# A recommendation tower on one core: one more field looked up by matmul, moves by ScalarE and VectorE, tile 2's layers ahead of the last products, the last tile moved half by half

## The chip, the core and the metric

The kernel runs on one core of a Trainium2 chip. A core has TensorE (matmuls; results go to the accumulator memory PSUM), ScalarE and VectorE (element-wise work; called ACT and DVE in the profile), GpSimd (POOL; here it issues gathers) and SyncE (SP; here it issues plain DMAs). The metric is the device time of one execution in microseconds (us), less is better.

## What is computed

For 512 samples there are 26 ids each, one for each embedding table, and a dense vector of 128 numbers. `ids` has 26 columns; table 3 has 125000 rows, the others between 1000 and 12500.

```python
e = jnp.stack([tbl_0[ids[:, 0]], ..., tbl_25[ids[:, 25]]], axis=1)      # 512 x 26 x 128
combined = jnp.concatenate([dense_output[:, None, :], e], axis=1)       # 27 fields
interactions = jnp.einsum('bfd,bgd->bfg', combined, combined)
iu, ju = jnp.triu_indices(27, k=1)                                      # 351 pairs
z = jnp.concatenate([dense_output, interactions[:, iu, ju]], axis=1)
h = jnp.concatenate([z, r_dense_output], axis=1)                        # 607 columns
h = jnp.maximum(h @ W_top1 + b_top1, 0.0)                               # 512
h = jnp.maximum(h @ W_top2 + b_top2, 0.0)                               # 256
y = h @ W_top3                                                          # 1
```

## The kernel before

The batch is cut into four tiles of 128 samples (t = 0 to 3). Field 0 is the dense vector, fields 1 to 26 are the embeddings. `CT` holds every field of every sample with the 128 dimensions on the partitions. There are three stages.

**Look-ups.** Seven fields whose tables have 1000 rows (`ONEHOT`) are not gathered. Their whole table is loaded (`tab`, 125 partitions of 8 rows) and multiplied by a one-hot matrix of the ids (`look_up`). Each number of the table is split into a `high` part (ScalarE) and a `low` part (VectorE, L666), so every table costs 8 products with `high` and 8 with `low` of 512 columns. VectorE makes most of the one-hot matrix (L658), ScalarE its last two slices (`KA = 2`). ScalarE copies the found rows of all four tiles to `CT` (`rows_found`). `spread_ids` puts the ids of a later table on all partitions. `FIRST_GROUPS` says ahead of which look-up tile 0's gathered groups are transposed.

**Gathers.** The other 19 fields of a tile are gathered by GpSimd, one indirect DMA for each field and tile (L270), in six groups (`GROUPS`). A group's rows are turned by TensorE (`transposes`, L324) into one of two PSUM tiles `pT`, and ScalarE or VectorE (`BY_ACT`) copies them into `CT` (`evacuate_group`). With only two `pT` tiles, a group waits for the copy of the group two before. Rows have two buffers, so the gathers of tile t wait for the transposes of tile t - 2.

**Tiles.** `products(t)` makes the interactions of each sample by a 128x32 by 128x27 product (L366), in two sets of 64 samples (`SETS`), each in its own PSUM bank. ScalarE copies the columns 13 to 26 of a set (`base_columns`) to `MG`, and VectorE lays columns 0 to 12 over it by a mask (`merge`, L616). Then `MG` is moved to `Z`, where layer 1 can read the pairs along the partitions: 16 pieces, from quadrant s of the partitions to quadrant j. For tiles 0 and 1 (`BY_DMA = 2`) the sync queue does this by 16 DMAs once both sets are merged (L243); for tiles 2 and 3 ScalarE and VectorE do it set by set (`move`), VectorE for tile 2 with a two-input maximum (`copy_one_port`) and for tile 3 with a plain copy. Layer 1 has four blocks; each is one dense product (L371) and products with the pairs (L381). Layer 2 (L394) and layer 3 (L402) follow with relus between them (`hidden1`, `hidden2`), and `result` copies the scores to `y`. All of a tile but the last accumulates in `pH`, a single buffer, so layer 1 of a tile waits for `y` of the tile before; layer 1 of the last tile has blocks of its own (`last_blocks`).

Each engine's program is written out in order by hand, and the engines wait on semaphores alone. TensorE's order behind the look-ups is: products(0), transposes of tile 1, products(1), then layers of tiles 0 and 1 with tile 2's transposes between them, products(2), layer 1 of tile 2, the rest of tile 3's transposes, products(3), layers 2 and 3 of tile 2, and the layers of tile 3. Sync's queue loads ids, tables and the weights (60 pieces for the pairs' weights `w1z`), then moves tiles 0 and 1, then stores `y`.

Of the kernel before, what the change touches and what calls it, by code (L numbers as in the profile page):

```python
# [19 lines left out]
ONEHOT = [1, 13, 18, 20, 23, 24, 26]  # L20
NOH = len(ONEHOT)
PT = 125
ROWS = {1: 1000, 13: 1000, 18: 1000, 20: 1000, 23: 1000, 24: 1000, 26: 1000}
# [9 lines left out]
GROUPS = [[2, 3, 4], [5, 6, 7, 8], [9, 10, 11, 12], [14, 15, 16, 17], [19, 21], [22, 25]]  # L33
# [43 lines left out]
def dlrm_tower(nc, dense, ids, ids_by_table, tables, w1, b1, w2, b2, w3, out):  # L77
# [3 lines left out]
    with ctx:  # L81
# [25 lines left out]
        w1s = sb("w1s", [P, HID1])  # L107
# [29 lines left out]
        last_blocks = [pS[:, 0, 0:P], pT[0][:, 0, :], pS[:, 1, 0:P], pT[1][:, 0, :]]  # L137
# [44 lines left out]
        z_in = [sem(f"z_in{t}") for t in range(BY_DMA)]  # L182
# [17 lines left out]
        def _(sp):  # L200
# [36 lines left out]
            sp.wait_ge(z_zero, 2)  # L237
# [47 lines left out]
        def move_merged(copy, quadrants, t, r, done):  # L285
            q0 = r * PER_SET
            for s in quadrants:
                for j in range(QUADS):
                    n = min(KZ, BLOCKS - KZ * j)
                    dst = Z[t % 2][PAD * j:PAD * j + FIELDS, s, 0:n, q0:q0 + PER_SET]  # L290
                    last = copy(dst, MG[t % 2][of_quadrant(s), KZ * j:KZ * j + n, q0:q0 + PER_SET])
            last.then_inc(done, 1)
# [15 lines left out]
        def _(pe):  # L308
# [77 lines left out]
            def layer2(t):  # L386
# [3 lines left out]
                for k0, ready in ((0, h1_dve), (2, h1_act)):  # L390
                    pe.wait_ge(ready, t + 1)
                    for m in range(M2):
                        for k in (k0, k0 + 1):
                            last = nc.tensor.matmul(pH[m][:, 2, :], w2_sb[:, k, m * P:(m + 1) * P], h1[t % 2][:, k, :],  # L394
# [352 lines left out]
```

## Time and profile before

| | us |
|---|---|
| median of 3 runs (lowest, highest) | 125.8 (125.27, 127.47) |
| the profiled execution | 124.36 |
| its span | 122.6 |
| TensorE busy with matmuls, with weight loads | 96.2, 78.1 |
| VectorE busy | 62.3 |
| ScalarE busy | 57.5 |
| GpSimd busy | 74.3 |

The span is the time from the first to the last instruction in the trace; the rest of the execution's own time lies around it. The profile counts an engine as busy while it executes. The mean granted clock of TensorE over the span is 0.916 of full speed. The chain of waits is followed back from the last instruction: at each step to what released it.

### The profile page before, as it was taken

Reading aid. Unit: us, or ns where it says so; the run is one execution under the profiler, and the core shown is the slowest. Engines: PE = TensorE matmul, PEld = TensorE weight load, DVE = VectorE, ACT = ScalarE, POOL = GpSimd, SP = SyncE. Lnnn points to the kernel's source line nnn. Section 1 sums busy time; section 2 is a strip of 40 time slices with the busy share of each in tenths; the row PEclk is TensorE's granted clock in tenths of the full one; section 3 lists DMA queues with packets and bytes.
Section 4 is the critical chain, followed back from the end, with each engine's and each line's share of the span. In section 5 each row is a group of like instructions: output and inputs, shape, how many; then the busy total and the mean of one; then the engine's idle time right before and its main releaser. Section 6 shows DMA issues by size and latency. Waiting matters only on the chain.

```text
span 122.6 us, 3516 instructions
## 1 busy us (share of the span) xinstructions
PE 96.2 (78%) x1480; PEld 78.1 (64%) x1480; DVE 62.3 (51%) x121; ACT 57.5 (47%) x104; POOL 74.3 (61%) x87
## 2 busy tenths in 40 slices
PE   4959999999999876439669877996343985699793
PEld 4637677686688565318659737875333984596790
DVE  5889999999999801610171050112168133155211
ACT  4497999799899221620110510232179024166121
POOL 4678787777877877878787777778787840000000
PEclk9999999999999999955579999999997699559999
DMA  3999999785494221323222331212121210000000
GB/s 56 232 237 223 215 201 178 197 224 140 121 319 96 64 71 48 79 65 85 70 70 67 78 78 46 64 43 68 44 70 43 70 43 0 5 5 0 0 0 1
DMA packets 8571, 11.39 MB, mean 93 GB/s; under 512 B 4096, under 2 KB 5888, under 8 KB 8544
## 3 DMA queue, kind: packets, MB, share of 16 engines
q1 hardware_dynamic: 6124, 6.19, 21.6%
q0 software_dynamic: 2432, 4.99, 15.6%
q8 instruction: 11, 0.18, 0.6%
q14 instruction: 4, 0.03, 0.1%
HBM read 10.70 MB, written 0.00 MB: 87 GB/s over the span
## 4 chain that ended last, share of the span: by engine, by line
PE 31%; POOL 30%; issue 16%; SPq 8%; ACT 6%; DMA 5%; DVE 3%; POOLq 0%
POOL rows L270 30%; PE pS L366 10%; PE pS L381 9%; SPq L243 8%; PE pS L394 6%; ACT Z L485 3%; PE pT L324 2%; DMA rows<-in_tbl_dram,ids_sb 2%; DMA ids_sb<-in_ids_dram 2%; ACT CT L485 2%; PE pT L381 1%; DMA Z<-MG 1%; PE pS L371 1%; DVE Z L603 1%; PE pS L402 1%
## 5 line engine op out<-in xcount | busy, mean ns | idle before, releaser
L270 POOL DMA_INDIRECT rows<-in_tbl_dram,ids_sb x76 | 73.0, 961 | 24.3 <-issue 22.2
L658 DVE TENSOR_TENSOR onehot<-row_f,pS 125x1536 fp32r<-125x1536 f32 x14 | 23.9, 1746 | 0.6 <-PE pS L333 0.6
L366 PE MATMUL pS<-CT 128*32 128x27 f32 x1024 | 15.4, 212 | 9.2 <-issue 5.2
L381 PE MATMUL pS<-Z,w1z 128*128 128x128 f32 x112 | 16.5, 294 | 7.1 <-ACT Z L485 3.7
L366 PEld LDWEIGHTS pS<-CT 128*32 128x32 f32 x1024 | 13.5, 128 | 12.0 <-issue 9.9
L381 PEld LDWEIGHTS pS<-Z,w1z 128*128 128x128 f32 x112 | 14.9, 207 | 7.9 <-DVE Z L607 3.8
L346 PE MATMUL pS<-onehot,high 125*128 125x512 f32 x56 | 16.0, 432 | 0.4 <-ACT high L485 0.4
L616 DVE COPY_PREDICATED MG<-mask,pS 128x208 f32<-128x208 int32 x8 | 3.0, 381 | 25.9 <-ACT MG L485 23.1
L324 PE MATMUL pT<-ident,rows 128*128 128x128 f32 x76 | 12.5, 291 | 3.9 <-DVE CT L603 2.5
L346 PE MATMUL pS<-onehot,low 125*128 125x512 f32 x56 | 14.0, 393 | 0.0
L485 ACT COPY CT<-pT 128x512 f32<-128x512 f32 (+1 forms) x12 | 11.1, 926 | 5.8 <-PE pT L324 5.8
L346 PEld LDWEIGHTS pS<-onehot,high 125*128 125x128 f32 x56 | 11.0, 208 | 3.3 <-ACT high L485 0.8
L324 PEld LDWEIGHTS pT<-ident,rows 128*128 128x128 f32 x76 | 8.5, 145 | 7.2 <-issue 4.2
L529 ACT ACTIVATE h<-pS,b_sb 128x128 f32<-128x128 f32 x7 | 2.2, 364 | 23.0 <-PE pS L381 18.8
L485 ACT COPY MG<-pS 128x224 f32<-128x224 f32 x8 | 2.8, 345 | 21.0 <-PE pS L366 21.0
L603 DVE COPY CT<-pT 128x384 f32<-128x384 f32 (+2 forms) x12 | 10.0, 833 | 4.7 <-PE pT L324 4.6
L346 PEld LDWEIGHTS pS<-onehot,low 125*128 125x128 f32 x56 | 10.4, 188 | 2.4 <-DVE low L666 0.2
L666 DVE TENSOR_TENSOR low<-tab,high 125x256 fp32r<-125x256 f32 x28 | 10.0, 417 | 0.4 <-ACT high L485 0.4
L394 PE MATMUL pS<-h,w_sb 128*128 128x128 f32 x64 | 9.4, 307 | 0.8 <-ACT h L529 0.8
L394 PEld LDWEIGHTS pS<-h,w_sb 128*128 128x128 f32 x64 | 8.7, 218 | 1.3 <-issue 0.8
L503 ACT ACTIVATE away<-pS,row_f 125x512 f32<-125x512 f32 x14 | 8.8, 682 | 1.5 <-PE pS L336 1.5
L485 ACT COPY CT<-pS 128x512 f32<-128x512 f32 x7 | 7.5, 1073 | 3.4 <-PE pS L346 2.8
(47 smaller groups left out, 83.6 us busy)
## 6 DMA issues: line engine op xcount, KB each, us to landing
tab<-in_tbl_dram SPq DMA_DIRECT2D x7, 480.0 KB
rows<-in_tbl_dram,ids_sb POOLq DMA_INDIRECT x76, 2.8
w1x<-in_W_top_dram SPq DMA_DIRECT2D x2, 256.0 KB, 6.2
w_sb<-in_W_top_dram SPq DMA_DIRECT2D x1, 512.0 KB, 10.6
Z<-MG SPq DMA_DIRECT2D x24, 16.0 KB
w1z<-in_W_top_dram SPq DMA_DIRECT2D x14, 26.0 KB
dense_sb<-in_r_dense_output_dram SPq DMA_DIRECT2D x1, 256.0 KB, 4.6
w1z<-in_W_top_dram SPq DMA_DIRECT2D x16, 4.0 KB
```

The source lines that it names most:

```text
L243: sp.dma_start(Z[t % 2][PAD * j:PAD * (j + 1), s, 0:n, :], MG[t % 2][PAD * s:PAD * (s + 1), KZ * j:KZ * j + n, :]).then_inc(z_in[t], 16)
L270: pool.indirect_dma_start(out=rows[t % 2][:, PLACE[f], :], out_offset=None, in_=tables[f - 1][:, :], in_offset=bass.IndirectOffsetOnAxis(a ...
L324: last = nc.tensor.transpose(pT[i % 2][:, n, :], rows[t % 2][:, PLACE[f], :], ident[:, :])
L346: last = nc.tensor.matmul(pF[i % 2], part[:, i % 2, k * DIM:(k + 1) * DIM], onehot[:, i % 2, k, :], start=(part is high and k == 0), stop= ...
L366: last = nc.tensor.matmul(gram_bank(t, r)[PAD * s:PAD * (s + 1), :, q], sample, sample[:, 0:FIELDS], start=True, stop=True)
L381: last = nc.tensor.matmul(layer1_block(t, m), w1z[:, k, m * P:(m + 1) * P], Z[t % 2][:, :, k, :], start=False, stop=(k == KZ - 1))
L394: last = nc.tensor.matmul(pH[m][:, 2, :], w2_sb[:, k, m * P:(m + 1) * P], h1[t % 2][:, k, :], start=(k == 0), stop=(k == M1 - 1))
L485: return nc.scalar.copy(dst, src)
L503: last = nc.scalar.activation(away[:, a, :], pJ[i % 2][0:PT, :], ACT.Abs, bias=rows_of(i)[:, k:k + 1], scale=-1.0)
L603: return nc.vector.tensor_copy(dst, src)
L658: nc.vector.tensor_tensor(onehot[:, i % 2, ks, :], rows_of(i)[:, ks, None].to_broadcast(shape), pI[i % 2][0:PT, None, :].to_broadcast(shap ...
L666: last = nc.vector.tensor_tensor(low[:, i % 2, cols], tab[:, i % TABS, cols], high[:, i % 2, cols].bitcast(fp32), ALU.subtract)
```

## The change

Field 21, whose table has 1250 rows, joins the looked-up fields (fourth of now eight), with ten slices of 125 rows; the last two groups of gathers are then one of three fields, `[19, 22, 25]`, so a tile has five groups and 18 gathers. The sixteen DMAs for each of tiles 0 and 1 go; ScalarE and VectorE move every tile, tiles 0 to 2 in pieces over both sets at once (27x128 elements, the last piece of each quadrant 27x64), the last tile set by set. TensorE takes layer 1 of tiles 0 and 1 ahead of tile 2's transposes that stood before them, and layers 2 and 3 of tile 2 as well as the dense products of the last tile ahead of products(3). ScalarE's and VectorE's orders follow. For tile 3 the PSUM places of the layer blocks change. The sum of the two dense weight blocks is written over the first (`w1s`). The 60 pieces of `w1z` are spread behind four tables instead of three.

```diff
-ONEHOT = [1, 13, 18, 20, 23, 24, 26]
+ONEHOT = [1, 13, 18, 21, 20, 23, 24, 26]
-GROUPS = [[2, 3, 4], [5, 6, 7, 8], [9, 10, 11, 12], [14, 15, 16, 17], [19, 21], [22, 25]]
+GROUPS = [[2, 3, 4], [5, 6, 7, 8], [9, 10, 11, 12], [14, 15, 16, 17], [19, 22, 25]]
-FIRST_GROUPS = {2: (0,), 3: (1,), 4: (2,), 5: (3,), 6: (4, 5)}
-BY_ACT = (False, True, False, True, False, True)
-BY_DMA = 2
+FIRST_GROUPS = {2: (0,), 3: (1,), 4: (2,), 5: (3,), 6: (4,)}
+BY_ACT = (False, True, False, True, False)
...
-        last_blocks = [pS[:, 0, 0:P], pT[0][:, 0, :], pS[:, 1, 0:P], pT[1][:, 0, :]]
+        last_blocks = [pS[:, i, 0:P] for i in (0, 4, 1, 5)]
+        def layer2_block(t, m):
+            return pT[m][:, 2, :] if t == TILES - 1 else pH[m][:, 2, :]
+        def layer3_row(t):
+            return pT[0][0:1, 3, :] if t == TILES - 1 else pY
...
-            for t in range(BY_DMA):
-                sp.wait_ge(merged, SETS * (t + 1))
-                for s in range(QUADS):
-                    for j in range(QUADS):
-                        n = min(KZ, BLOCKS - KZ * j)
-                        sp.dma_start(Z[t % 2][PAD * j:PAD * (j + 1), s, 0:n, :],
-                                     MG[t % 2][PAD * s:PAD * (s + 1), KZ * j:KZ * j + n, :]).then_inc(z_in[t], 16)
...
+        def moves_done(t):
+            return t + 1 if t < TILES - 1 else TILES - 1 + SETS
...
             def layer1_pairs(t, m):
-                if t < BY_DMA:
-                    pe.wait_ge(z_in[t], 16 * QUADS * QUADS)
-                else:
-                    pe.wait_ge(z_dve, SETS * (t - BY_DMA + 1))
-                    pe.wait_ge(z_act, SETS * (t - BY_DMA + 1))
+                pe.wait_ge(z_dve, moves_done(t))
+                pe.wait_ge(z_act, moves_done(t))
...
             products(1)
-            transposes(2, 0)
             layer1(0)
+            transposes(2, 0)
             transposes(2, 1)
             layer2(0)
             layer3(0)
+            layer1(1)
             transposes(2, 2)
-            layer1(1)
             transposes(2, 3)
             layer2(1)
             layer3(1)
-            for g in range(4, NG):
-                transposes(2, g)
+            transposes(2, 4)
             products(2)
             transposes(3, 0)
             transposes(3, 1)
             layer1(2)
-            for g in range(2, NG):
-                transposes(3, g)
-            products(3)
+            transposes(3, 2)
             layer2(2)
+            transposes(3, 3)
             layer3(2)
+            transposes(3, 4)
             pe.wait_ge(merged, SETS * t)
+            pe.wait_ge(y_ready, t)
             for m in range(M1):
                 layer1_dense(t, m)
+            products(t)
             for m in range(M1):
                 layer1_pairs(t, m)
-            pe.wait_ge(y_ready, t)
             layer2(t)
             layer3(t)
...
             base_columns(0, 0)
             base_columns(0, 1)
             groups(1, range(NG))
+            move(0, 0, 1)
             base_columns(1, 0)
             base_columns(1, 1)
+            move(1, 0, 1)
             hidden1(0)
...
-            base_columns(3, 0)
-            base_columns(3, 1)
-            move(3, 0)
             hidden2(2)
-            t = TILES - 1
-            move(t, 1)
-            hidden1(t)
-            hidden2(t)
+            groups(3, (3, 4))
+            for r in range(SETS):
+                base_columns(3, r)
+                move(3, r, r)
+            hidden1(3)
+            hidden2(3)
```

TensorE's order from the first transposes of tile 3 on. A row is a line of the code, the operation, the tiles and the shape, with the count behind it. `CT` as an operand marks products, `Z,w1z` the pairs of layer 1, `xT` its dense part, `h` layers 2 and 3. Before:

```order
L366 MATMUL pS<-CT 32x27 x128
L324 MATMUL pT<-ident,rows 128x128 x7
L371 MATMUL pS<-xT,w1s 128x128
L381 MATMUL pS<-Z,w1z 128x128 x4
...
L324 MATMUL pT<-ident,rows 128x128 x12
L366 MATMUL pS<-CT 32x27 x128
L394 MATMUL pS<-h_0,w_sb 128x128 x8
L402 MATMUL pS<-h,w_sb 1x128 x2
L371 MATMUL pS<-xT,w1s 128x128
L371 MATMUL pT<-xT,w1s 128x128
```

The same stretch with the change:

```order
L378 MATMUL pS<-Z,w1z 128x128 x4
L324 MATMUL pT<-ident,rows 128x128 x4
L391 MATMUL pS<-h_0,w_sb 128x128 x8
L324 MATMUL pT<-ident,rows 128x128 x4
L399 MATMUL pS<-h,w_sb 1x128 x2
L324 MATMUL pT<-ident,rows 128x128 x3
L371 MATMUL pS<-xT,w1x 128x128 x4
L366 MATMUL pS<-CT 32x27 x128
L378 MATMUL pS<-Z,w1z 128x128 x16
L391 MATMUL pT<-h_1,w_sb 128x128 x8
```

Layers 2 and 3 of tile 2 and the four dense products of tile 3 moved from behind the last products to ahead of them; the pairs now follow the products directly.

VectorE's order in the look-ups, at the new table and at the last two, with the change:

```order
L656 TENSOR_TENSOR onehot<-row_f,pS 125x1536
L656 TENSOR_TENSOR onehot<-row_f,pS 125x2560
L664 TENSOR_TENSOR low<-tab,high 125x320 x4
...
L656 TENSOR_TENSOR onehot<-row_f,pS 125x1536 x2
L664 TENSOR_TENSOR low<-tab,high 125x256 x4
L599 COPY CT<-pT 128x3x4x32
L656 TENSOR_TENSOR onehot<-row_f,pS 125x1536 x2
L664 TENSOR_TENSOR low<-tab,high 125x256 x4
```

The new table's second one-hot piece has five slices and its `low` parts 320 columns; the copy of the last group stands ahead of the last table, where it stood behind it.

## Rows read from the trace of the kernel before

**Rows 1.** Page, part 2: TensorE's granted clock in tenths, 40 slices of the span.
```profile
PEclk9999999999999999955579999999997699559999
```
**Rows 2.** Chain of waits: start us, us, what ended last there.
```profile
51.25 2.50 DMA rows<-in_tbl_dram,ids_sb
...
61.83 0.39 DVE MG L616
...
72.58 1.72 DMA Z<-MG
```
**Rows 3.** Page part 5, gathers; then GpSimd's timeline: start us, us, instruction.
```profile
L270 POOL DMA_INDIRECT rows<-in_tbl_dram,ids_sb x76 | 73.0, 961 | 24.3 <-issue 22.2
...
98.67 0.94 POOL L270 DMA_INDIRECT rows<-in_tbl_dram,ids_sb  x1 [0.30 <-issue]
```
**Rows 4.** VectorE's timeline in the look-ups; last row by form: busy us, mean ns.
```profile
10.11 3.41 DVE L658 TENSOR_TENSOR onehot<-row_f,pS 125x1536 fp32r<-125x1536 f32 x2
13.44 1.43 DVE L666 TENSOR_TENSOR low<-tab,high 125x256 fp32r<-125x256 f32 x4
14.78 3.41 DVE L658 TENSOR_TENSOR onehot<-row_f,pS 125x1536 fp32r<-125x1536 f32 x2
...
38.71 1.42 DVE L666 TENSOR_TENSOR low<-tab,high 125x256 fp32r<-125x256 f32 x4
...
L603 DVE COPY CT<-pT 128x384 f32<-128x384 f32 x4 | 3.3, 828 | 0.2 <-PE pT L324 0.2
```
**Rows 5.** ScalarE's timeline, tiles 2 and 3.
```profile
89.89 3.93 ACT L485 COPY Z<-MG 27x64 f32<-27x64 f32 x16
...
108.29 0.34 ACT L485 COPY MG<-pS 128x224 f32<-128x224 f32 x1 [2.90 <-PE pS L366]
```
**Rows 6.** TensorE's timeline from the first product: start us, us, instructions.
```profile
43.40 2.78 PE L366 MATMUL pS<-CT 128*32 128x27 f32 x184 [1.10 <-ACT CT L485]
...
55.25 3.26 PE L366 MATMUL pS<-CT 128*32 128x27 f32 x162 [0.77 <-ACT CT L485]
...
74.35 1.16 PE L381 MATMUL pS<-Z,w1z 128*128 128x128 f32 x8 [1.65 <-DMA Z<-MG]
...
77.80 1.06 PE L381 MATMUL pS<-Z,w1z 128*128 128x128 f32 x8
...
83.99 1.96 PE L366 MATMUL pS<-CT 128*32 128x27 f32 x145 [0.94 <-ACT CT L485]
...
93.97 2.05 PE L381 MATMUL pS<-Z,w1z 128*128 128x128 f32 x8 [3.66 <-ACT Z L485]
...
98.87 1.06 PE L381 MATMUL pS<-Z,w1z 128*128 128x128 f32 x8
99.76 1.04 PE L324 MATMUL pT<-ident,rows 128*128 128x128 f32 x8
...
103.35 2.71 PE L366 MATMUL pS<-CT 128*32 128x27 f32 x208 [0.88 <-ACT CT L485]
...
108.15 3.27 PE L394 MATMUL pS<-h,w_sb 128*128 128x128 f32 x16
...
114.09 1.16 PE L381 MATMUL pS<-Z,w1z 128*128 128x128 f32 x8 [0.75 <-DVE Z L603]
...
117.77 2.04 PE L394 MATMUL pS<-h,w_sb 128*128 128x128 f32 x16
```
**Rows 7.** Groups by form, the move's copies: busy us, mean ns, idle before.
```profile
L485 ACT COPY Z<-MG 27x64 f32<-27x64 f32 x24 | 5.8, 241 | 0.3
...
L607 DVE TENSOR_TENSOR Z<-MG 27x64 f32<-27x64 f32 x12 | 2.6, 220 | 0.2
...
L485 ACT COPY Z<-MG 27x32 f32<-27x32 f32 x8 | 1.7, 213 | 0.1
```
**Rows 8.** Stretches: each engine's busy us, then PEclk (granted clock), DMA.
```profile
94.00:95.00 1.00, 1.00 (x5) 1.00 (x6) 0.63 (x1) 0.91 (x1) 0.70 (x2) 0.50 0.23 66
```
**Rows 9.** VectorE's timeline, the last result.
```profile
120.68 0.28 DVE L640 COPY y<-pS 1x128 f32<-1x128 f32 x1 [0.93 <-PE pS L402]
```

More of the change, by code:

```diff
@@ L181, in dlrm_tower @@
         z_zero = sem("z_zero")
-        z_in = [sem(f"z_in{t}") for t in range(BY_DMA)]
         z_dve = sem("z_dve")
@@ L283, in merged_columns, with move_merged @@
             return MG[t % 2][:, 0:n, r * PER_SET:(r + 1) * PER_SET]
-        def move_merged(copy, quadrants, t, r, done):
-            q0 = r * PER_SET
+        def moves_done(t):
+            return t + 1 if t < TILES - 1 else TILES - 1 + SETS
+        def move_merged(copy, quadrants, t, samples, done):
             for s in quadrants:
@@ L401, in layer3 @@
                     pe.wait_ge(ready, t + 1)
-                    last = nc.tensor.matmul(pY, w3_sb[:, k:k + 1], h2[:, k, :], start=(k == 0), stop=(k == M2 - 1))
+                    last = nc.tensor.matmul(layer3_row(t), w3_sb[:, k:k + 1], h2[:, k, :], start=(k == 0), stop=(k == M2 - 1))
                 last.then_inc(y_ps, 1)
@@ L512, in base_columns, with move @@
                 act.wait_ge(gram, SETS * t + r + 1)
-                if t >= BY_DMA:
-                    act.wait_ge(z_in[t - BY_DMA], 16 * QUADS * QUADS)
+                if t >= 2:
+                    act.wait_ge(z_dve, moves_done(t - 2))
                 copy(merged_columns(t, r, BLOCKS), gram_bank(t, r)[:, SHIFT:FIELDS, :]).then_inc(copied, 1)
-            def move(t, r):
-                act.wait_ge(merged, SETS * t + r + 1)
-                act.wait_ge(h1_ps, 2 * (t - 1))
-                move_merged(copy, BY_ENGINE[0], t, r, z_act)
+            def move(t, first, last):
+                act.wait_ge(merged, SETS * t + last + 1)
+                if t >= 2:
+                    act.wait_ge(h1_ps, 2 * (t - 1))
+                move_merged(copy, BY_ENGINE[0], t, slice(first * PER_SET, (last + 1) * PER_SET), z_act)
             def hidden1(t):
@@ L616, in merge, with move @@
                 nc.vector.copy_predicated(merged_columns(t, r, SHIFT), keep, gram_bank(t, r)[:, 0:SHIFT, :]).then_inc(merged, 1)
-            def move(t, r):
-                dve.wait_ge(merged, SETS * t + r + 1)
-                dve.wait_ge(h1_ps, 2 * (t - 1))
-                move_merged(copy if t == TILES - 1 else copy_one_port, BY_ENGINE[1], t, r, z_dve)
+            def move(t, first, last):
+                dve.wait_ge(merged, SETS * t + last + 1)
+                if t >= 2:
+                    dve.wait_ge(h1_ps, 2 * (t - 1))
+                move_merged(copy if t == TILES - 1 else copy_one_port, BY_ENGINE[1], t,
+                            slice(first * PER_SET, (last + 1) * PER_SET), z_dve)
             def hidden1(t):
@@ L690, in _ @@
             groups(1, range(NG))
+            move(0, 0, 1)
+            pad(2)
+            pad(3)
             merge(1, 0)
             merge(1, 1)
-            pad(2)
-            pad(3)
-            groups(2, (0,))
+            move(1, 0, 1)
             hidden1(0)
-            groups(2, (1,))
+            groups(2, (0, 1))
             hidden2(0)
             result(0)
-            groups(2, (2,))
             hidden1(1)
-            groups(2, (3,))
+            groups(2, (2, 3))
             hidden2(1)
             result(1)
-            groups(2, range(4, NG))
+            groups(2, (4,))
             merge(2, 0)
             merge(2, 1)
-            move(2, 0)
-            move(2, 1)
+            move(2, 0, 1)
             groups(3, (0, 1))
             hidden1(2)
-            groups(3, range(2, NG))
-            merge(3, 0)
-            merge(3, 1)
-            move(3, 0)
+            groups(3, (2,))
             hidden2(2)
+            groups(3, (3,))
             result(2)
-            move(3, 1)
-            t = TILES - 1
-            hidden1(t)
-            hidden2(t)
-            result(t)
+            groups(3, (4,))
+            for r in range(SETS):
+                merge(3, r)
+                move(3, r, r)
+            hidden1(3)
+            hidden2(3)
+            result(3)
 _INS = (["r_dense_output", "ids", "ids_by_table"] + [f"tbl_{i}" for i in range(TABLES)]
```

32 lines of the change are left out of this document (14 added, 18 removed).

## The prediction

> **What bounds the kernel now.** I read the page's slices first: TensorE's granted clock is at its upper level (9 in the row, 2.4 GHz) through the look-ups, and falls to half three times behind them [rows 1]. The chain of waits comes second. Up to 50 us it consists of GpSimd's gathers; then one gather lands 2.50 us after the last one of tile 1 is out, and later the chain goes from the merge of tile 1's second half (61.83) through sixteen DMAs on the sync queue to the last landing at 72.58 + 1.72 = 74.30 [rows 2]. GpSimd issues 76 gathers of 961 ns and never rests; the last begins at 98.67 [rows 3]. So for tiles 1 and 3 gathers are late, and for tile 1 the move by DMA. The reader should see, third, that the look-ups are a full stage of their own: VectorE goes from one table to the next in 14.78 - 10.11 = 4.67 us without a pause and ends its last `low` at 38.71 + 1.42 = 40.13 [rows 4]; the last products with that `low` and ScalarE's copy of the field follow, and the first product of tile 0 begins at 43.40 [rows 6]. Nothing in that stage waits for GpSimd.
>
> **The change part by part.** All times are against this execution's span, 122.6 us.
>
> *One more look-up, with 1250 rows.* A table of 1000 rows has two one-hot pieces of three slices on VectorE, 13.44 - 10.11 = 3.33 us together, and four parts of `low`, 14.78 - 13.44 = 1.34 us [rows 4]. Field 21 has ten slices: three, then five, so 3.33 x 8/6 = 4.4 us, and `low` 1.34 x 10/8 = 1.7 us: 6.1 us. Group 4 now has three fields; its copy takes 828 ns [rows 4] in place of a two-field one, and it stands before the last `low`, which was not so before: +0.8 us on the way, while the copy behind it goes. Since VectorE had no slack, the last `low` ends 6.1 + 0.8 = 6.9 us later; a little of the fixed cost per instruction scales less, so I take **+6.6 us**: products of tile 0 at 50.0. Ends for this term: TensorE keeps VectorE's pace, 16 products and two spreads in 4.67 us, so if it alone set the stage its 20 more would take 4.67 x 20/16 = 5.8 us; 6.9 is the other end.
>
> *Four gathers fewer.* 4 x 1.25 us (961 ns and 0.3 us between two), so GpSimd ends 5.0 us earlier, at about 94.6 [rows 3]. Tile 1's last rows land near 51.2, while the products of tile 0 still run, so the wait for them goes. From the first product to tile 1's second merge took 61.83 - 43.40 = 18.4 us [rows 2, 6]; without the landing wait and one evacuation it is about 1.6 us less. Products of tile 1 start at 60.2 and end at 66.1 (before: 55.25 and about 61.3). They ran at half clock then; I keep that.
>
> *Moves of tiles 0 and 1 by ScalarE and VectorE.* The DMA wait (61.83 to 74.30) is gone. In its place each engine makes 8 copies per tile: six of 27x128, two of 27x64. The rows have 213 ns for 32 elements, 241 for 64 on ScalarE, 220 for 64 on VectorE [rows 7]; extended by the same 28 ns per 32 elements a copy of 128 is about 0.30 us (ends: 0.24, no growth, and 0.48, in proportion). 6 x 0.30 + 2 x 0.24 = 2.3 us per tile and engine. Tile 0's lie beside the transposes and first products of tile 1, tile 1's beside layer 1 of tile 0 (4.7 us), so they cost nothing on the path; at 0.48 they still fit.
>
> *TensorE's middle stretch.* Behind products(1) nothing waits long any more, so the stretch is TensorE's own: layer 1 of a tile takes 77.80 + 1.06 - 74.35 = 4.5 us behind its first dense block, which adds 0.2 (four blocks of pairs alone take 117.77 - 114.09 = 3.7, so a dense one has (4.5 - 3.7)/4); layer 2 to the result takes 120.68 + 0.28 - 117.77 = 3.2; eight transposes take 1.04 [rows 6, 9]. Layer 1 (4.7), 7 transposes (0.9), layers 2 and 3 (3.2), layer 1 (4.7), 8 transposes (1.0), layers 2 and 3 (3.2), 3 transposes with their copy (0.4 + 0.8): 18.9 us, so tile 2's products start at 85.0. Layer 1 of tile 0 now starts where the clock is still half: 0 to 1.5 us (the surcharge below), I take 0.6: **85.6, where it was 83.99**. The 5.0 us that GpSimd saves and the 10 us of DMA wait are thus spent: the look-up costs 6.6, and work of tiles 0 and 1 that lay in the waits still has to be done.
>
> *Tile 2's move.* From products(2) to the first pairs of layer 1 took 93.97 - 83.99 = 10.0 us [rows 6], of which 3.93 were ScalarE's sixteen copies from 89.89 [rows 5]. Eight wide ones take 2.3, but start after the second merge (0.4 later): 10.0 - 1.6 + 0.4 = 8.8 us. One pause inside these products was longer than in the other tiles, so 8.8 may be 8.4; I take 8.6: pairs at 94.2.
>
> *Layer 1 of tile 2.* It took 98.87 + 1.06 - 93.97 = 5.96 us, against 4.5 at full clock: the clock stood at 0.50 when it began [rows 6, 8]. Half clock for one stretch thus costs 1.5 us. TensorE now idles about 2.3 us instead of 3.66 before it. I keep most of it: 5.8 us, ending at 100.0 (before 99.93).
>
> *Layers 2 and 3 of tile 2 ahead of the last products.* They delay the products: four transposes beside the relu (0.7), layer 2 (2.0), four transposes (0.5), layer 3 (0.4), three transposes (0.4), four dense blocks (0.9) and a hand-over make 5.0 us. Products(3) starts at 105.0, where it was 103.35 [rows 6]. The 3.27 us of layer 2 behind the products go.
>
> *Last tile half by half.* Second half's products are done 108.29 - 103.35 = 4.94 us after the start [rows 5, 6]. The first half is moved meanwhile (1.9 us: 6 x 0.24 and 2 x 0.21). Then one base copy (0.34) and one merge (0.39) [rows 2, 5], one move (1.9) and three hand-overs (0.1 together), with up to 0.4 because ScalarE is still in the first move: 8.1 us from products to pairs, where it was 114.09 - 103.35 = 10.74. Pairs at 113.1. From the pairs to the span's end were 122.6 - 114.09 = 8.5 us [rows 6], so 121.6 at full clock.
>
> *The clock there.* Before, layer 3 and the dense blocks left only 0.75 us idle ahead of the pairs [rows 6]. Now TensorE idles from the end of products(3) to the pairs, 113.1 - 110.0 = about 3 us. The two nearest rows are 0.75 us (clock full) and 3.66 us (clock half) [rows 1, 6, 8]. The price lies between 0 and 1.5 us, with more in a rival. It is nearer to the long one; I take 0.8. Sum: **122.4, that is 0.2 us under 122.6**.
>
> The page "TensorE: Matmul & The Clock Gate" of the Trainium skill, section "HAM oscillation — how this bites in real kernels", describes a kernel in which each burst of matmuls behind a wait starts cold, and it speaks against the new order of the last tile. By that rule the last pairs start at half clock, and with the row's surcharge the sum would be 123.1 instead of 122.4.
>
> Of the execution's own time: it took 124.36 us, 1.76 outside the span; the median of the three runs is 125.8. I add the difference to the median: 125.8 - 0.2 = **125.6 us**. Two per cent, what a measurement of this kernel can tell from no change, are 2.5 us.
>
> **The rivals.**
> 1. *The clock holds.* Layer 1 of tile 0 and 2 and the last pairs run at 2.4 GHz: 0.6 + 1.3 + 0.8 = 2.7 us less, and products(1) up to 1 us less. For it: the idle stretches of tiles 1 and 2 shrink. Against: around 52 and 104 us the clock fell although TensorE was at work for a good part of both slices [rows 1]. 122 to 123.3 us; chance 0.20, of it 0.12 under -2%.
> 2. *Slower: half clock through the whole last tile.* Place: the pairs and layer 2 behind the 3 us idle. At half, eight passes take 2.05 us and not 1.16, and layer 2 took 3.27 and not 2.04 [rows 6]. The 3.7 us of pairs (114.09 to 117.77) double and layer 2 gains 1.2: +4.9, less the 0.8 counted, so +4 on 125.6 = 129.6. It decides from 2.7 us upward (2.5 + 0.2), about six tenths of it. For it: the idle gap is new, and once down the clock stayed down over two products stages (5555, 559999). Against: tile 2's layer 1 got it back within the stage. Wide copies in proportion to their size (0.48 us) would lean the same way, +1.1 us in tile 2. 0.18.
> 3. *GpSimd remains the bound and the look-up is not on the path.* Then the whole last tile moves up by 5.0 us: 120.8. For it: gathers are 30% of the chain. Against: VectorE and TensorE had no pause in the look-ups, and tile 3's last transposes now come at 104, some 7 us after their rows have landed. 0.08.
>
> **How the numbers follow.** Forecast 0.54, rivals 0.20, 0.18, 0.08. Faster by over 2%: 0.12 + 0.08 = 0.20. Slower: 0.18. Within: 0.62. The forecast's own range is 124.3 to 127.3 (look-up term 5.8 to 6.9; clock prices 0 to 1.5). The range of 8 in 10 goes to 122.2, which takes in the clock's rival, and to 129.2, which takes in most of the slow one: outside are 0.08 and about 0.09.
>
> **What would show it.** The first products should start near 50.0 us in the timeline of TensorE (rather than 49.2 if TensorE bounds the look-ups); GpSimd's last gather begin near 93.7; no row of the sync queue between the weights and `y`; products of tile 2 near 85.6; wide copies near 0.30 us in the groups by form; pairs of the last tile near 113; the clock's slice under them decides between forecast and the first two rivals. The prediction is wrong if the products of tile 0 start before 48 or after 51.5, or if a wait for data appears in the middle stretch.

## The result: 3.9% slower

The changed kernel took 130.51 us (median of 4 runs, 129.34 to 130.83) against 125.56 us (125.27 to 127.47) of the kernel before: a ratio of 1.0385, interval 1.030 to 1.047. Forecast were 125.6 us and a range up to 129.2. The profiled execution took 130.44 us, its span 128.6, so the span grew by 6.0 us over the 122.6 on which the sum was made. Ratios here, and further down, compare undisturbed executions alone, so that a ratio need not be the quotient of two medians; where too few of those were left there is none.

The page of the changed kernel: the span, then busy us with shares and counts, the granted clock in 40 slices, and the queue that brings the engines' code:

```profile
span 128.6 us, 3551 instructions
...
PE 104.2 (81%) x1498; PEld 84.8 (66%) x1498; DVE 72.6 (56%) x136; ACT 63.1 (49%) x113; POOL 72.3 (56%) x84
...
PEclk9999999999999999999558999998555599995589
...
q8 instruction: 12, 0.20, 0.6%
```

The clock fell three times as before [rows 1]. The second fall now lasts four slices, and the third lies under the last pairs, where it had come back before. TensorE's timeline at the places that the prediction named (start us, us, instruction, count, then the idle time ahead of it and what ended it):

```profile
51.22 2.58 PE L366 MATMUL pS<-CT 128*32 128x27 f32 x163 [1.10 <-ACT CT L482]
...
61.31 2.18 PE L366 MATMUL pS<-CT 128*32 128x27 f32 x142 [0.98 <-DVE CT L599]
64.88 1.96 PE L366 MATMUL pS<-CT 128*32 128x27 f32 x114 [1.39 <-issue]
...
86.61 1.73 PE L366 MATMUL pS<-CT 128*32 128x27 f32 x123 [1.09 <-DVE CT L599]
90.26 2.03 PE L366 MATMUL pS<-CT 128*32 128x27 f32 x128 [1.92 <-issue]
94.26 0.32 PE L366 MATMUL pS<-CT 128*32 128x27 f32 x5 [1.97 <-issue]
...
97.89 2.05 PE L378 MATMUL pS<-Z,w1z 128*128 128x128 f32 x8 [1.20 <-ACT Z L482]
...
103.61 1.06 PE L378 MATMUL pS<-Z,w1z 128*128 128x128 f32 x8
...
109.98 1.53 PE L366 MATMUL pS<-CT 128*32 128x27 f32 x158
113.55 1.03 PE L366 MATMUL pS<-CT 128*32 128x27 f32 x98 [2.04 <-issue]
117.50 6.51 PE L378 MATMUL pS<-Z,w1z 128*128 128x128 f32 x32 [2.93 <-ACT Z L482]
123.85 2.04 PE L391 MATMUL pT<-h,w_sb 128*128 128x128 f32 x16
```

Read against [rows 6]: tile 0's products start at 51.22 where they started at 43.40; from there to tile 2's products it is 35.4 us where it was 40.6; the products of tile 2 stop twice, 1.92 and 1.97 us, with nothing that the profile shows to wait for ("issue"), and the second stop is five products ahead of the end; the pairs of tile 2 start at 97.89 (before 93.97) and end at 104.67 (99.93); the last pairs start at 117.50 (114.09), take 6.51 us (3.7), and follow 2.93 us of idle time.

| stage | before, us | after, us | difference | forecast |
|---|---|---|---|---|
| to the first products | 43.40 | 51.22 | +7.8 | +6.6 |
| to tile 2's products | 40.6 | 35.4 | -5.2 | -5.0 |
| products of tile 2 to its pairs | 10.0 | 11.3 | +1.3 | -1.4 |
| layer 1 of tile 2 | 6.0 | 6.8 | +0.8 | -0.2 |
| from there to tile 3's products | 3.4 | 5.3 | +1.9 | +1.6 |
| tile 3's products to its pairs | 10.7 | 7.5 | -3.2 | -2.6 |
| pairs to the end | 8.5 | 11.1 | +2.6 | +0.8 |
| sum | 122.6 | 128.6 | +6.0 | -0.2 |

Three stages behind the look-ups came within 0.6 us. Nine tenths of the miss of 6.2 us lie in three other stages: tile 2's move (2.7), its layer 1 (1.0) and the end (1.8); the look-ups add 1.2, and the three near ones take 0.5 off. Of the 2.7 us, 1.97 are the second stop; another 0.7 lies in the products themselves, which took 4.1 us without their stops where they took 3.4, since the granted clock was down from 89 us on.

The copies of the moves, by form (busy us, mean ns), and then GpSimd's last gather in its timeline:

```profile
L482 ACT COPY Z<-MG 27x128 f32<-27x128 f32 x18 | 5.3, 295 | 1.1 <-DVE MG L612 0.9
...
L603 DVE TENSOR_TENSOR Z<-MG 27x128 f32<-27x128 f32 x18 | 5.1, 281 | 0.3
```

```profile
95.35 0.94 POOL L267 DMA_INDIRECT rows<-in_tbl_dram,ids_sb  x1 [0.30 <-issue]
```

295 and 281 ns for 128 elements, where 0.30 us was taken from [rows 7]. The last gather starts at 95.35 us, 3.3 us earlier than before and not 5.0, as the 72 gathers took 985 ns in the mean instead of 961; nothing waits for it: TensorE turns its rows at 108.3.

### The profile page after: what moved, and what is told of

It reads as the page before. It is cut to its first block, busy times and chain, and to the rows that moved or that the text cites. A ratio compares the mean times of both kernels' runs of the same rounds, so it can differ in the third digit from the quotient of the medians.

```text
span 128.6 us, 3551 instructions
## 1 busy us (share of the span) xinstructions
PE 104.2 (81%) x1498; PEld 84.8 (66%) x1498; DVE 72.6 (56%) x136; ACT 63.1 (49%) x113; POOL 72.3 (56%) x84
## 4 chain that ended last, share of the span: by engine, by line
PE 56%; DVE 18%; issue 15%; ACT 9%; POOL 1%; POOLq 0%; ACTq 0%
PE pS L378 15%; PE pS L366 11%; PE pS L346 11%; DVE onehot L656 9%; PE pS L391 5%; DVE low L664 4%; PE pS L371 4%; PE pT L324 4%; ACT Z L482 3%; DVE CT L599 3%; PE pT L404 2%; PE pT L391 1%; PE pS L333 1%; PE pS L399 1%; ACT away L500 1%
## 5 line engine op out<-in xcount | busy, mean ns | idle before, releaser
L656 DVE TENSOR_TENSOR onehot<-row_f,pS 125x1536 fp32r<-125x1536 f32 (+1 forms) x16 | 28.4, 1814 | 1.1 <-PE pS L333 1.1
L378 PE MATMUL pS<-Z,w1z 128*128 128x128 f32 x128 | 21.8, 333 | 4.1 <-ACT Z L482 4.1
L378 PEld LDWEIGHTS pS<-Z,w1z 128*128 128x128 f32 x128 | 20.7, 249 | 4.5 <-DVE Z L599 3.0
L366 PEld LDWEIGHTS pS<-CT 128*32 128x32 f32 x1024 | 12.7, 124 | 14.2 <-issue 12.4
L346 PE MATMUL pS<-onehot,high 125*128 125x512 f32 x66 | 19.3, 436 | 1.2 <-DVE onehot L656 0.6
L346 PE MATMUL pS<-onehot,low 125*128 125x512 f32 x66 | 17.5, 410 | 0.0
L599 DVE COPY CT<-pT 128x384 f32<-128x384 f32 (+1 forms) x12 | 11.0, 913 | 8.8 <-PE pT L324 8.8
L664 DVE TENSOR_TENSOR low<-tab,high 125x256 fp32r<-125x256 f32 (+1 forms) x32 | 11.7, 427 | 0.4 <-ACT high L482 0.4
L482 ACT COPY Z<-MG 27x128 f32<-27x128 f32 (+2 forms) x40 | 10.5, 263 | 2.2 <-DVE MG L612 1.8
L482 ACT COPY CT<-pT 128x512 f32<-128x512 f32 x8 | 8.7, 1084 | 2.1 <-PE pT L324 2.0
L482 ACT CAST high<-tab 125x1024 fp32r<-125x1024 f32 (+1 forms) x8 | 8.7, 1089 | 0.4 <-DMA tab<-in_tbl_dram 0.4
```

The lines of the kernel that those rows point to most:

```text
L346: last = nc.tensor.matmul(pF[i % 2], part[:, i % 2, k * DIM:(k + 1) * DIM], onehot[:, i % 2, k, :], start=(part is high and k == 0), stop= ...
L366: last = nc.tensor.matmul(gram_bank(t, r)[PAD * s:PAD * (s + 1), :, q], sample, sample[:, 0:FIELDS], start=True, stop=True)
L378: last = nc.tensor.matmul(layer1_block(t, m), w1z[:, k, m * P:(m + 1) * P], Z[t % 2][:, :, k, :], start=False, stop=(k == KZ - 1))
L482: return nc.scalar.copy(dst, src)
L599: return nc.vector.tensor_copy(dst, src)
L656: nc.vector.tensor_tensor(onehot[:, i % 2, ks, :], rows_of(i)[:, ks, None].to_broadcast(shape), pI[i % 2][0:PT, None, :].to_broadcast(shap ...
```

## Experiments

**Where the pauses come from.** Of the two stops in products(2) one was in the sum, inside the 10.0 us that this stage took before; the second was not. The kernel before had this one:

```profile
87.79 1.39 PE L366 MATMUL pS<-CT 128*32 128x27 f32 x111 [1.84 <-issue]
```

The instruction queue of the changed kernel's page moved 12 packets and 0.20 MB, some 16 KB each. From 87 to 89 us, ahead of the end of the first stop, the queues show one such packet:

```profile
q8 instruction: 1, 0.02, 4.1%
```

and the same row answers for 91 to 93 us, with 4.3% for its share; the stops end at 90.26 and 94.26. In finer stretches these two packets start at 87.6 and 91.4 us, and three more at 52.3, 62.5 and 111.1 us: each of the five stops in this trace ends 2.3 to 2.9 us after the start of such a packet. The other seven packets pass without a stop in the timeline. The page "Runtime: NRT & Kernel Launch" of the Trainium skill, section "Instruction fetch mechanics", says that an engine's code is refilled in blocks of 16 KiB, 256 instructions, and that crossing a border is mostly hidden. The packet size agrees with this trace (0.20 MB in 12); "mostly hidden" holds for those seven, but not for the five in the products, where 256 instructions, 128 loads and 128 products, are used up in some 2 us and each stop takes 0.94 to 2.04 us. So a theory F: stops lie at borders of such blocks, which are 128 products apart, and code that comes ahead moves them. Its rival, theory G, takes the stops for chance or for contention with the gathers.

Run warm1, the code shorter by 16 instructions:

```diff
-WARM_UP = 5
+WARM_UP = 1
```

> The changed kernel with one warm-up matmul instead of five, so 16 instructions fewer ahead of everything else on TensorE (each of the four fp32 warm-ups is two loads and two products in the trace). Theory F (code blocks): the pauses inside the products come from TensorE's code, which the instruction queue brings in pieces of 16384 bytes; each pause ends 2.4 to 2.8 us after such a piece is asked for, and in the products of tile 2 the third border lies five products ahead of the end, so there are two pauses (1.92 and 1.97 us). With 16 instructions fewer that border falls behind the products: one pause there, tile 2's second set done about 2.0 us earlier, the whole 1.5 to 2.2 us faster than the changed kernel. Rival theory G: the pauses come from contention with the gathers and lie where they lie by chance: two pauses of about 2 us stay in products(2), time within 0.5 us of the changed kernel (130.5).

Measured: 126.87 us, ratio 1.005 (0.9995 to 1.011), span 125.0. TensorE in tile 2's products and behind:

```profile
85.96 1.99 PE L366 MATMUL pS<-CT 128*32 128x27 f32 x131 [1.09 <-DVE CT L599]
89.95 2.01 PE L366 MATMUL pS<-CT 128*32 128x27 f32 x125 [2.01 <-issue]
91.90 0.69 PE L324 MATMUL pT<-ident,rows 128*128 128x128 f32 x2
93.51 1.22 PE L324 MATMUL pT<-ident,rows 128*128 128x128 f32 x5 [0.92 <-issue]
```

The first border moved by exactly eight products, from 123 to 131. The second moved from 251 to two transposes beyond the 256 products. The stop there remains (0.92 us) but the moves go on beside it, and the pairs of tile 2 start at 95.43 instead of 97.89. The gain was more than the stop's 2 us: the first products were 0.3 us earlier, and layer 1 of tile 2 took 5.9 us instead of 6.8, with the full clock back one block of pairs earlier.

Run warm9, the code longer by 16 instructions (`WARM_UP = 9`).

> The control to it: nine warm-up matmuls, 16 instructions more. Theory F: the third border falls about eight products further ahead of the end of products(2), so both pauses stay there, the second followed by about 13 products instead of 5; time as the changed kernel, 130.5, up to 1 us more for the longer warm-up. Rival G: the pauses vary without order. A third view, that the warm-up itself holds the clock up, expects this kernel faster than the changed one by up to 1 us in the first look-up and one warm-up slower.

Measured: 129.88 us, ratio 1.028 (1.020 to 1.036), span 128.7.

```profile
52.30 2.48 PE L366 MATMUL pS<-CT 128*32 128x27 f32 x155 [1.10 <-ACT CT L482]
...
89.56 3.96 PE L366 MATMUL pS<-CT 128*32 128x27 f32 x243 [1.09 <-DVE CT L599]
94.74 0.32 PE L366 MATMUL pS<-CT 128*32 128x27 f32 x13 [1.22 <-issue]
```

The second border stands at 243, as forecast, but the first, at 115, cost nothing, which was not expected: 1.22 us of stop in all, where it should have been as the changed kernel. What ate the gain lies ahead: nine warm-ups end at 5.9 us, the first products are 1.1 us later, and by tile 2's products the lag has grown to 2.95 us. So a border near the start of the products can be hidden. Its packet starts at 88.6 us here, while TensorE still waits for the last copy (the products start at 89.56); in the changed kernel it starts at 87.6, 1.0 us behind the products' start. The third view, of a warm-up that pays, is refuted: the first eight products with `high` took 3.78 us with one, five and nine warm-ups.

Run shiftmid leaves the start alone and takes the same 16 instructions into the wait ahead of products(1):

```diff
+            for _ in range(4):
+                nc.tensor.matmul(pS[:, 2, 0:P], ident[:, :], ident[:, :], start=True, stop=True)
             products(1)
```

> A cleaner test of theory F (code borders), which leaves the start alone: the changed kernel with four filler products (16 instructions) in the 0.98 us in which TensorE waits ahead of the products of tile 1. The borders in products(2) move from behind product 123 and 251 to about 115 and 243. The first then lies near enough to the stage's start that its code is asked for while TensorE still waits for the last copy, as in the kernel with nine warm-ups, so one pause of 1.9 us goes and one near product 243 stays. Expected: products(2) 5.4 to 6.2 us instead of 8.0, span 126 to 127.3 (the changed kernel had 128.6), the first products still at 51.2. Rival G (pauses by chance or by contention): products(2) takes 7 to 8 us and the time equals that of the changed kernel in the same session.

Measured: 128.72 us, ratio 1.023 (1.014 to 1.032), span of the profiled one 129.2 (four others had 126.6 to 127.5).

```profile
68.74 0.50 PE L378 MATMUL pS<-Z,w1z 128*128 128x128 f32 x3
70.95 0.72 PE L378 MATMUL pS<-Z,w1z 128*128 128x128 f32 x5 [1.71 <-issue]
...
89.12 3.71 PE L366 MATMUL pS<-CT 128*32 128x27 f32 x243 [1.09 <-DVE CT L601]
94.57 0.32 PE L366 MATMUL pS<-CT 128*32 128x27 f32 x13 [1.74 <-issue]
```

One stop in products(2), at 243, 5.8 us from the first product to the last instead of 8.0: as forecast. The packet of the border at 115 starts at 88.7 us, again ahead of the products. But the same shift brought a border close behind the products of tile 1, and layer 1 of tile 0 now stops for 1.71 us after three products with pairs, where it had run through. The borders are a resource to be placed over the whole program, and moving one moves all.

Run after2 is the changed kernel again, timed beside shiftmid.

> The changed kernel once more, as it is, beside the two others on one chip: ratio 1.03 to 1.047 again, two pauses of 1.6 to 2.0 us in the products of tile 2, the last near product 251, and pairs of the last tile over 6 us. If its products(2) have one pause here or its time falls near 127, the price of the code borders was chance.

Measured: 130.43 us (127.96 to 132.16; a ratio was not given). Its trace has the same two stops behind the same products:

```profile
86.63 1.65 PE L366 MATMUL pS<-CT 128*32 128x27 f32 x123 [1.09 <-DVE CT L599]
90.27 2.15 PE L366 MATMUL pS<-CT 128*32 128x27 f32 x128 [1.99 <-issue]
94.27 0.32 PE L366 MATMUL pS<-CT 128*32 128x27 f32 x5 [1.85 <-issue]
```

As to the place of the stops theory G falls: wherever code was put in or taken out ahead, the counts in front of the stops moved by that many products, and in the repeat they did not move. As to their price the repeat is less clear: one of its four executions took 127.96 us, less than any of shiftmid (128.44), and it is not the one traced. How long one stop takes does vary, from 1.57 to 1.97 us for the last one over three traces of the same code ahead.

**The cold pairs.** Run fill3 keeps TensorE at work in its last idle stretch:

```diff
             products(t)
+            for _ in range(12):
+                nc.tensor.matmul(pT[0][:, 0, :], ident[:, :], ident[:, :], start=True, stop=True)
             for m in range(M1):
                 layer1_pairs(t, m)
```

> The changed kernel with twelve filler products (identity by identity, into a PSUM block that nobody reads) between the last tile's products and its pairs, where TensorE idled 2.93 us; 12 x 0.22 = 2.7 us of work at full clock. Theory C (clock): the 6.51 us of the last 16 products with pairs fall to about 3.7 us, the granted clock there is 1.00, and the time falls by 2.5 us to about 128.0. Rival: the pairs are slow for another reason (operands in Z just written by two engines, PSUM banks), they still take over 6 us, and the fillers cost 0 to 0.3 us on top.

Measured: 127.44 us (125.80 to 130.55; without a ratio), span 125.6 against 128.6.

```profile
114.15 2.94 PE L475 MATMUL pT<-ident 128*128 128x128 f32 x24
117.16 3.81 PE L378 MATMUL pS<-Z,w1z 128*128 128x128 f32 x32
120.80 2.04 PE L391 MATMUL pT<-h,w_sb 128*128 128x128 f32 x16
```

The pairs take 3.81 us and layer 2 starts 3.1 us earlier than in the changed kernel. Theory C, the clock, holds, and the rival falls: same operands, same banks, same copies ahead of them, other clock. In all six traces with the gap of 2.93 us the pairs took 6.0 to 6.7 us, in the three with fillers 3.81.

Run warm1fill3 has both mends.

> The changed kernel with both mends at once: one warm-up instead of five (code borders moved) and twelve filler products ahead of the last pairs. Theory F + C, two independent prices: the border's 3.6 us (128.6 to 125.0 in the profiled spans) and the cold pairs' 6.01 - 3.8 = 2.2 us add up, span near 122.8, time 0.975 to 0.995 of the kernel before. Rival: they overlap (whoever mends the one gets part of the other, since both work on the clock), span near 125, ratio about 1.005. In either case the eighth look-up stays paid: first products near 51 us.

Measured: 126.17 us, ratio 0.990 (0.984 to 0.995). It lies inside the range for two separate prices, at its upper part. The profiled execution had a span of 124.5, nearer to the rival's 125 than to the 122.8 forecast, with two blocks of tile 0's layer 1 at half clock; all ten executions had 122.4 to 125.8. So it stays open whether the two prices add up in full: on warm1 the fillers brought 1.5 points of the ratio (1.005 to 0.990). With both mended the change is 1% faster than the kernel before.

**The look-up.** Run gather21 takes field 21 back to the gathers and keeps the rest of the change:

```diff
-ONEHOT = [1, 13, 18, 21, 20, 23, 24, 26]
+ONEHOT = [1, 13, 18, 20, 23, 24, 26]
-GROUPS = [[2, 3, 4], [5, 6, 7, 8], [9, 10, 11, 12], [14, 15, 16, 17], [19, 22, 25]]
+GROUPS = [[2, 3, 4], [5, 6, 7, 8], [9, 10, 11, 12], [14, 15, 16, 17], [19, 21], [22, 25]]
-BY_ACT = (False, True, False, True, False)
+BY_ACT = (False, True, False, True, False, True)
```

> The changed kernel with field 21 gathered again (seven look-ups, 19 gathers and six groups a tile); moves by the engines, order and last tile stay as changed. Theory L (the look-up is what costs): the first products start near 43.6 us instead of 51.2, tile 1's last rows land near 53.8 again, tile 2's products start near 80 instead of 86.6, and then the last gathers (landing near 101.5) hold the last transposes; products of tile 3 near 103.5, span 119.5 to 124 depending on the clock, so the time 121 to 126, 4 to 9 us faster than the changed kernel. Rival O (the order is what costs: layers of tile 2 ahead, half-by-half moves, cold pairs): the gain is under 3 us, time 127.5 to 130.

Measured: 124.85 us, ratio 0.989 (0.982 to 0.995), span 123.1.

```profile
45.25 2.77 PE L366 MATMUL pS<-CT 128*32 128x27 f32 x184 [1.11 <-ACT CT L484]
...
80.61 2.15 PE L366 MATMUL pS<-CT 128*32 128x27 f32 x141 [0.94 <-ACT CT L484]
84.03 1.53 PE L366 MATMUL pS<-CT 128*32 128x27 f32 x115 [1.27 <-issue]
...
101.89 0.69 PE L324 MATMUL pT<-ident,rows 128*128 128x128 f32 x2 [1.97 <-DMA rows<-in_tbl_dram,ids_sb]
...
112.14 6.29 PE L378 MATMUL pS<-Z,w1z 128*128 128x128 f32 x32 [2.93 <-ACT Z L484]
```

Theory L, the look-up, came as forecast: tile 2's products 6 us earlier than with the look-up, then a wait of 1.97 us for the last rows at 101.89. About 5% separate this kernel from the changed one, but that is not all the look-up's own: here products(2) have one stop. Against warm1, whose products(2) have one too, the gap is 1.6% (0.989 to 1.005), some 2 us. So the eighth look-up itself costs about 2 us at the end. The rest of the 5% goes with the second stop and the clock behind it; that part is a difference between runs and not an experiment of its own.

Run before21 does the look-up alone, in the kernel before (same tables as the change; the sum of the dense weights over the first block).

> The kernel before with field 21 looked up and nothing else of the change (the sum of the dense weights lies over the first block, for room). Theory L: the first products start 6.6 to 7.8 us later than 43.4, near 51; behind them tile 1's DMA moves (12.5 us from merge to landing) shift with them, pairs of layer 1 of tile 1 near 80 instead of 74.35, and the GpSimd time saved is worth nothing: span 127.5 to 130, ratio 1.04 to 1.06. By the borders of the code (19 products more ahead of products(2), which had its pause behind product 145), that pause moves to about product 126 and a second one comes near 254. Rival S: gathers were the bound, the last tile moves up with them, span 118 to 121.

Measured: 135.32 us (133.99 to 137.49; without a ratio), span 132.7, slower than every other kernel here and than forecast.

```profile
50.36 2.57 PE L366 MATMUL pS<-CT 128*32 128x27 f32 x163 [1.10 <-ACT CT L485]
...
90.87 1.53 PE L366 MATMUL pS<-CT 128*32 128x27 f32 x127 [1.25 <-DVE CT L603]
93.69 1.83 PE L366 MATMUL pS<-CT 128*32 128x27 f32 x128 [1.29 <-issue]
97.70 0.26 PE L366 MATMUL pS<-CT 128*32 128x27 f32 x1 [2.17 <-issue]
...
117.88 3.65 PE L394 MATMUL pS<-h,w_sb 128*128 128x128 f32 x16
```

The borders fell where the count put them, behind product 127 and 255, one product ahead of the end. Both stops came (1.29 and 2.17 us), a third of 2.67 us in the last products, and layer 2 of tile 2 took 3.65 us at half clock. Rival S, by which fewer gathers move the last tile up, is refuted.

**The moves.** Run beforemoves moves tiles 0 and 1 in the kernel before by the two engines:

```diff
-            for t in range(BY_DMA):
-                sp.wait_ge(merged, SETS * (t + 1))
...
+            def move_whole(t):
+                act.wait_ge(merged, SETS * (t + 1))
+                move_merged(copy, BY_ENGINE[0], t, 0, z_act, SETS)
...
             groups(1, range(NG))
+            act.wait_ge(z_zero, 2)
+            move_whole(0)
             base_columns(1, 0)
             base_columns(1, 1)
+            move_whole(1)
```

> The kernel before with tiles 0 and 1 moved by ScalarE and VectorE in wide pieces instead of by 32 DMAs; seven look-ups, orders and last tile as before. Expected: layer 1 of tiles 0 and 1 and the products of tile 2 come some 2 us earlier (the 1.0 and 1.65 us of waits for the DMAs go), but tile 3's last rows land near 101.5 as before, so the last products start near 103 and the time is the same: ratio 0.985 to 1.0. Rival: the moves' 4.6 us on each engine delay the copies of the transposed groups and it is slower, up to 1.01; other rival: the whole 2.6 us arrive at the end, ratio 0.98.

Measured: 123.31 us, ratio 0.976 (0.970 to 0.981): better than forecast.

```profile
101.52 0.44 PE L316 MATMUL pT<-ident,rows 128*128 128x128 f32 x2 [2.10 <-DMA rows<-in_tbl_dram,ids_sb]
102.83 2.81 PE L358 MATMUL pS<-CT 128*32 128x27 f32 x204 [0.87 <-ACT CT L475]
107.10 0.66 PE L358 MATMUL pS<-CT 128*32 128x27 f32 x52 [1.45 <-issue]
107.68 2.05 PE L384 MATMUL pS<-h,w_sb 128*128 128x128 f32 x16
```

The last products do start where they did, at 102.83 behind the last rows (before 103.35 [rows 6]). What was not expected is the clock: layer 2 of tile 2 took 2.05 us instead of 3.27. So the ratio is that of the other rival (0.98), but not by its mechanism: the last products did not start 2.6 us earlier. Of the parts tested by themselves the move by engines is the best. The two spans (121.3 and 122.6) show only 1.3 of the 3 us that the ratio gives; the profiled execution of the kernel before, 124.36 us, lay below the three timed beside it, so the two traces can't show the rest.

**The order in the last tile.** Run g21behind puts layers 2 and 3 of tile 2 behind the last products again, on gather21.

> Field 21 gathered and the last tile moved half by half, but layers 2 and 3 of tile 2 stand behind the last products again, with the dense blocks behind them. The start of the last products (103 to 104, bound by the last gathers' rows) stays. Layers 2, 3 and the dense blocks then cover the moves: pairs about 9.4 us behind the start of the products instead of 7.9 (they wait for layer 3 of tile 2 and its result), but warm: 3.7 us instead of 6.3. So 1.0 us faster than the one with the layers ahead and no fillers (123.1 in its span, 124.85 in time): span near 122, ratio 0.975 to 0.985. Rival: work ahead of the products is what shortens the end, so it is 1.5 us slower than that kernel, ratio near 1.0.

Measured: 124.82 us, ratio 0.989 (0.979 to 0.999), as gather21, and not the 0.975 to 0.985 forecast.

```profile
103.98 0.69 PE L324 MATMUL pT<-ident,rows 128*128 128x128 f32 x2 [1.95 <-DMA rows<-in_tbl_dram,ids_sb]
105.55 2.94 PE L366 MATMUL pS<-CT 128*32 128x27 f32 x204 [0.88 <-ACT CT L482]
...
115.35 3.74 PE L378 MATMUL pS<-Z,w1z 128*128 128x128 f32 x32
```

Inside the last tile it came as forecast: from the products to the pairs 9.8 us instead of 7.9, the pairs warm, 3.7 us instead of 6.3; the two together are 0.7 us less than in gather21 (13.5 to 14.2), and from the turning of the last rows to layer 2 of the last tile it is 14.9 us instead of 16.4, in part because the dense blocks no longer stand ahead of the products. But in this execution the last rows came 2.1 us later (103.98 to 101.89). Whether the order is worth anything by itself stays open within 1%.

**The best version.** Run gather21fill has gather21 with the twelve fillers.

> Field 21 gathered, the rest as changed, with the twelve fillers ahead of the last pairs. If the look-up was the wrong trade and the rest of the change is good once the cold pairs are mended: span 123.1 - 2.5 = 120.6, ratio to the kernel before 0.96 to 0.975, faster than both. Rival: the fillers only shift the loss (the engine falls to half clock later, in layers 2 and 3), ratio near 0.985.

Measured: 121.51 us, ratio 0.957 (0.950 to 0.963), span 120.0: faster than both kernels and a little better than forecast. The clock's row and the end of TensorE's timeline:

```profile
PEclk9999999999999999996799999999985999679999
```

```profile
102.26 0.44 PE L324 MATMUL pT<-ident,rows 128*128 128x128 f32 x2 [2.16 <-DMA rows<-in_tbl_dram,ids_sb]
...
111.60 3.81 PE L378 MATMUL pS<-Z,w1z 128*128 128x128 f32 x32
115.25 2.04 PE L391 MATMUL pT<-h,w_sb 128*128 128x128 f32 x16
```

Layers 2 and 3 kept the full clock, so the rival falls. Its last products wait for the last rows (102.26), and GpSimd is the bound there again.

## Why the prediction was wrong

**What bounds the kernel before.** Right in substance: beforemoves shows the DMA moves on the path, gather21 the last rows.

**The look-up, +6.6.** The term was near. First products started at 50.3 to 51.9 us in seven traces with eight look-ups (all but the one with nine warm-ups), and at 43.1 to 45.3 in the five with seven: 51.0 and 44.0 in the mean, 7.0 us. The rest of the 7.8 is this pair of executions: the first eight products with `high` took 3.78 us in the changed kernel and the ones with `low` 2.74, where the kernel before has 3.49 and 1.99; why is open, as the granted clock was 1.00 in both. That the start varies by up to 2 us between kernels that are alike up to there was nowhere in the range. Rival 3 (the gathers still bound) is refuted by before21.

**Gathers and wide moves.** The copies were right: 295 and 281 ns, beside other work, nothing on the path. The gathers saved 3.3 us and not 5.0, which changed nothing, since nothing waited for them.

**The middle stretch, tile 2's products at 85.6.** 86.61, by its own steps 0.2 us less than forecast behind the start.

**Tile 2's move, 8.6 us. This step failed.** I saw a pause in these products that was longer than in other tiles and counted it as one that might shrink by itself (8.4 to 8.8). It was a border in TensorE's code. With the look-up alone it lies behind product 127 (before21), with the rest of the change alone behind 141 (gather21), with both behind 123, where it was 145; and the next one then lies ahead of the stage's end. The stage took 11.3 us: 1.97 of the 2.7 us missing are that second stop, 0.7 the products behind the first one at the lower clock. The error was to read "issue" as noise and not to ask what lies at a fixed place in the code. Each products stage in [rows 6] had had its stop behind a count of its own (184, 162, 145, 208), and the counts could have been carried over to the new code.

**Layer 1 of tile 2, 5.8.** 6.8: the first stop began at 88.3 us, the granted clock fell in the stretch from 89 to 90 us, well ahead of the pairs, and came back only behind their second block. In the kernel before it fell just ahead of them (0.83 from 93 to 94 us, then 0.50 [rows 8]). This is the same failure again, by the clock. The stretch with the fall (us, busy us of each engine, granted clock, DMA):

```profile
89.00:90.00 1.00, 0.00 (x0) 0.00 (x0) 0.00 (x0) 0.00 (x0) 0.90 (x1) 0.52 0.23 66
```

**Layers ahead of the products, 5.0.** 5.3, right. **Half by half, 8.1.** 7.5, right.

**The clock at the last pairs, 0.8. This term was mis-sized.** The gap was 2.93 us as forecast, the clock was half, and the price was 2.6 us (11.1 - 8.5). I had the two bounds, 0.75 us idle at full and 3.66 at half, said that 3 us is nearer to the second, and then took half of the price. The rule of the Trainium skill on bursts that start cold (TensorE: Matmul & The Clock Gate, "HAM oscillation — how this bites in real kernels") agrees with the trace here and gave the better sum. A sum with the whole surcharge of the row, 1.5 us, would still have been 1.1 us too low, since the half clock lasted through nearly all pairs: 6.51 us instead of 3.7. Rival 2 had the place and the mechanism, but layer 2 was warm again, so it was not whole. One of its reasons was misread: the row of [rows 1] has three fives and a seven in the middle (5557), not four fives.

**The range.** Its top, 129.2, was built from rival 2 alone. Two such prices at once, the code's borders (about 4 us from the changed kernel to warm1 by their ratios, 2 of them the stop itself) and the cold pairs, were not in any case that I wrote.

**What stays open.** It is not shown why warm1 gained 3.4% where the visible stop is 1.6%. The two ratios come from two series of executions, and in a third, after2, one execution of the changed kernel took 127.96 us, within warm1's 125.63 to 128.22. What the stop does not explain went with the clock (0.9 us in layer 1 of tile 2, 0.5 in the last pairs) and with the start, and both vary between executions of one kernel, so their share is argued and not shown.

## What to carry to other kernels

Count the instructions of an engine that uses them up fast: here a stop of 0.9 to 2.7 us lay at a border of 256 instructions in nearly every stage of small products, and any edit far ahead moved the stops. Not every border costs: each stage of 256 products has two, and the one nearer to its start mostly passed without a stop; in warm9 and shiftmid its packet had started before the products did. A few instructions more or less can be worth as much as the change under study, so compare orders only with the stops at like places. When a new order leaves TensorE idle ahead of a dense stretch, as for 2.93 us here, price the stretch at half clock, or fill the gap: twelve products that nobody reads bought 1.5% on one version and 3% on another. And work taken off an engine is worth only what others wait for it at the end, not its busy time: four gathers fewer freed 3.3 us of GpSimd that nobody could use.

## What the hardware showed that was not expected

- Stops at borders of 256 instructions on TensorE: 0.9 to 2.7 us each inside the products (0.45 in one case in before21), none visible where the same count of instructions takes longer, as in the look-ups. The border behind product 123 cost 1.6 to 2.0 us in three traces, the one behind 115 nothing in two; there its packet starts ahead of the stage's first product, at 88.6 us for products at 89.56.
- The granted clock is at its upper level from the start (1.00 in every stretch up to 14 us, in both traces), and yet the first look-up's products ran slower (3.49 and 3.78 us for eight that later take 2.12); the execution's start alone moved the first products by up to 2.2 us between runs of like kernels.
- Twelve fillers kept the clock at 1.00 over 2.9 us in which without them it fell to 0.50.
